# A layer norm shared between ScalarE and VectorE, and a later norm's statistics taken one stage earlier

**Profiler page.** The page is one execution under the profiler, slowest core; times in us unless marked ns, Lnnn a source line. Parts: engine busy times, 40 slices in busy tenths (PEclk is TensorE's granted clock), DMA queues, the critical chain, the costliest instruction groups (busy, mean ns, idle before and its releaser), DMA issues. The chain is left out here.

```text
span 3804.1 us, 80199 instructions
## 1 busy us (share of the span) xinstructions
PE 3143.0 (83%) x29414; PEld 2057.8 (54%) x29414; DVE 2573.2 (68%) x4399; ACT 2013.4 (53%) x4179; POOL 566.0 (15%) x591
## 2 busy tenths in 40 slices
PE   3958699729329996869999999999999999718998
PEld 2932588619229996524444444444444444418998
DVE  5656244577665554488878988888888875375654
ACT  3726244218214442207777777777777767504443
POOL 0310011213024332300000000000000000004442
PEclk7979799859659998959999999999999989858999
DMA  6414777345423332420001000100000000204342
GB/s 219 147 61 134 87 81 81 34 139 177 139 70 101 106 87 62 185 71 10 11 14 26 17 18 11 27 19 18 11 18 11 6 10 2 70 20 135 95 106 42
DMA packets 219630, 254.65 MB, mean 67 GB/s; under 512 B 21856, under 2 KB 181600, under 8 KB 219104
## 3 DMA queue, kind: packets, MB, share of 16 engines
q1 hardware_dynamic: 198368, 221.50, 22.4%
q0 software_dynamic: 20992, 29.42, 3.8%
HBM read 171.86 MB, written 78.97 MB: 66 GB/s over the span
## 5 line engine op out<-in xcount | busy, mean ns | idle before, releaser
L1869 DVE TENSOR_REDUCE attn_pmax<-attn_psS 128x2 f32<-128x1024 f32 (+3 forms) x1152 | 1288.6, 1135 | 211.3 <-PE attn_psS L1763 132.3
L1847 ACT ACTIVATE attn_prob<-attn_psS 128x512 f32<-128x512 f32 (+3 forms) x2304 | 1167.1, 562 | 483.1 <-PE attn_psS L1782 362.0
L1807 PE MATMUL attn_psO<-attn_prob,causal_values 128*17 128x256 f32 (+2 forms) x8464 | 676.2, 392 | 15.4 <-ACT attn_oT L1853 15.3
L1757 PE MATMUL attn_psS<-causal_K,causal_Q 50*128 50x512 f32 (+3 forms) x2304 | 582.6, 500 | 60.9 <-DVE attn_pmax L1869 47.2
L1782 PE MATMUL attn_psS<-causal_Q,causal_K 50*128 50x512 f32 (+3 forms) x2304 | 508.5, 432 | 19.7 <-ACT attn_prob L1847 17.9
L1757 PEld LDWEIGHTS attn_psS<-causal_K,causal_Q 50*128 50x128 f32 x2304 | 231.0, 193 | 515.9 <-issue 337.8
L1782 PEld LDWEIGHTS attn_psS<-causal_Q,causal_K 50*128 50x128 f32 x2304 | 242.9, 189 | 108.4 <-ACT attn_prob L1847 59.6
L1723 POOL MEMSET causal_Q<- 2x1024 f32 x64 | 60.5, 945 | 1497.7 <-PE attn_psS L1788 1453.0
L1807 PEld LDWEIGHTS attn_psO<-attn_prob,causal_values 128*17 128x17 f32 x8464 | 141.7, 95 | 253.4 <-issue 121.8
L2264 DVE TENSOR_TENSOR favor_a<-favor_psA,favor_mask 128x512 f32<-128x512 f32 x128 | 82.4, 686 | 132.5 <-PE favor_psA L2084 132.4
L697 PE MATMUL top_b_x_psG<-top_b_x_aTp,top_b_x_w1p 128*128 128x320 f32 x768 | 134.5, 311 | 3.0 <-DVE top_b_x_w1p L901 3.0
(11 more groups left out here) (658 smaller groups left out, 4934.0 us busy)
## 6 DMA issues: line engine op xcount, KB each, us to landing
x_normed<-in_L_ffn_w SPq DMA_DIRECT2D x32, 1024.0 KB, 6.5
qk_pairs<-causal_split_parts SPq DMA_DIRECT2D x32, 512.0 KB, 2.7
tokens<-x_normed SPq DMA_DIRECT2D x12, 1024.0 KB, 10.0
qk_parts<-favor_split_parts SPq DMA_DIRECT2D x32, 384.0 KB, 2.7
favor_qs<-qk_parts SPq DMA_DIRECT2D x96, 128.0 KB
favor_ks<-qk_parts SPq DMA_DIRECT2D x96, 128.0 KB
causal_Q<-qk_pairs SPq DMA_DIRECT2D x192, 64.0 KB, 2.3
causal_K<-qk_pairs SPq DMA_DIRECT2D x192, 64.0 KB, 2.3
```

Source lines behind the costliest of these rows:

```text
L1757: mm = nc.tensor.matmul(psS[:, banks[b], 0:w], Q[n % QR][stack, p, qt * P:(qt + 1) * P], K[stack, ring, p, 0:w], start=True, stop=c < i, s ...
L1807: mm = nc.tensor.matmul(psO[32 * h:32 * h + DH + 1, q0:q1], V[:, kt, g * G + h, :], prob[:, prob_unit(n, kt) % PR, h, q0:q1], start=first, ...
L1847: nc.scalar.activation(prob[:, k % PR, 2 * p + b, q0:QB], psS[:, banks_of[ev][b], q0:QB], ACT.Exp, scale=DH ** -0.5).then_inc(s.st_done, 1)
L1869: nc.vector.tensor_reduce(pmax[:, n % 2, qt * G + 2 * p:qt * G + 2 * p + 2, c], psS[:, banks_of[ev][0]:banks_of[ev][0] + 2, 0:w], AX.X, AL ...
```

**Starting point.**

- median of 3 runs: 3839.11 us (3817.53 to 3842.03)
- the profiled execution: time, span: 3805.84 us, 3804.1 us
- TensorE's mean granted clock in it: 0.897
- busy over the span: PE 83%, DVE 68%, ACT 53%, POOL 15%
- 430 to 742 us (the linear attention's loop): PE busy 302.04 of 312 us, DVE 153.99, ACT 124.68, POOL 33.48
- 747 to 787 us (its norm): PE 0, DVE 39.67 of 40 us, ACT 0, POOL 26.72
- 3260 to 3290 us (in the causal attention's tail): PE 26.67 of 30 us, DVE 3.06, ACT 22.67
- 3290 to 3304 us (its end): PE 9.33 of 14 us, DVE 4.08, ACT 2.41
- 3304 to 3316 us (start of the last feed-forward): PE 0, DVE 11.58 of 12 us, ACT 1.16, POOL 1.08

**Computes.**

```python
# inside L0_attn: b, s, e = x.shape; its input is _layernorm(x)
attn = num / den[..., None]                      # linear attention
main = attn @ out_w + out_b
res = main + x
mu = jnp.mean(res, axis=-1, keepdims=True)
var = jnp.mean(jnp.square(res - mu), axis=-1, keepdims=True)
return gamma * (res - mu) * jax.lax.rsqrt(var + LN_EPS) + beta

# the whole
x = x + 0.5 * _L0_ffn_ref(_layernorm(x), ...)
x = x + _L0_attn_ref(_layernorm(x), ...)
x = x + 0.5 * _L0_ffn_ref(_layernorm(x), ...)
x = x + 0.5 * _L1_ffn_ref(_layernorm(x), ...)
x = x + _L1_attn_ref(_layernorm(x), ...)
x = x + 0.5 * _L1_ffn_ref(_layernorm(x), ...)
```

**Patch.** The norm behind the linear attention: ScalarE now makes `(x - mean) * rstd` of each tile as one activation with a scale and a bias, the bias `-mean * rstd` being made once for all tiles. VectorE multiplies by the gain and adds to the stream, four tiles to an operation, one group behind. The offset is added to the stream by GpSimd inside the attention's loop, behind the addition of the output's bias. The last router's statistics are made by VectorE in the causal attention: after the last of its maxima, one finished tile at each event of the plan, and the rest at the end.

```diff
 # favor_stage (the linear attention)
+                sp.dma_start(beta[:], beta_dram.partition_broadcast(P)).then_inc(s.w_in, 16)
...
                 def divided(t, j):
                     pool.wait_ge(s.normed, t + 1)
                     nc.gpsimd.tensor_tensor(xb[:, j % 2, :], xb[:, j % 2, :], ob[:], ALU.add).then_inc(s.based, 1)
+                    nc.gpsimd.tensor_tensor(m.x[:, t, :], m.x[:, t, :], beta[:], ALU.add).then_inc(s.x_based, 1)

 # favor_norm_stage
+    YT, YR = 4, 3
+    NY = NT // YT
...
             def _(act):
                 act.wait_ge(s.var_ready, 1)
                 nc.scalar.activation(b.rstd[:], b.t1[:], ACT.Sqrt).then_inc(s.root_ready, 1)
+                act.wait_ge(s.shifted, 1)
+                for g in range(NY):
+                    if g >= YR:
+                        act.wait_ge(s.added, g - YR + 1)
+                    for j in range(YT):
+                        t = g * YT + j
+                        nc.scalar.activation(y[:, g % YR, j, :], m.xn[:, t, :], ACT.Identity, bias=shift[:, t:t + 1],
+                                             scale=b.rstd[:, t:t + 1]).then_inc(s.normed, 1)
...
-            @block.gpsimd
-            def _(pool):
-                pool.wait_ge(s.w_in, 32)
-                with pool.Fori(0, NT // YR) as g:
-                    for j in range(YR):
-                        t = g * YR + j
-                        nc.gpsimd.tensor_tensor(m.x[:, t, :], m.x[:, t, :], beta[:], ALU.add).then_inc(s.based, 1)
...
             def _(dve):
                 norm_statistics(nc, dve, s, m, b, eps=1e-6, gathered=True)
-                dve.wait_ge(s.w_in, 32)
-                dve.sem_inc(s.added, YR)
-                with dve.Fori(0, NT // YR) as g:
-                    for j in range(YR):
...
-                        nc.vector.scalar_tensor_tensor(out=y[:, j, :], in0=m.xn[:, t, :],
-                                                       scalar=b.mean[:, bass.ds(t, 1)], in1=gamma[:],
-                                                       op0=ALU.subtract, op1=ALU.mult).then_inc(s.scaled, 1)
-                    for j in range(YR):
...
-                        nc.vector.scalar_tensor_tensor(out=m.x[:, t, :], in0=y[:, j, :],
-                                                       scalar=b.rstd[:, bass.ds(t, 1)], in1=m.x[:, t, :],
-                                                       op0=ALU.mult, op1=ALU.add).then_inc(s.added, 1)
+                nc.vector.scalar_tensor_tensor(out=shift[:], in0=b.mean[:], scalar=-1.0, in1=b.rstd[:],
+                                               op0=ALU.mult, op1=ALU.mult).then_inc(s.shifted, 1)
+                dve.wait_ge(s.w_in, 16)
+
+                def added(g):
+                    tiles = slice(g * YT, (g + 1) * YT)
+                    dve.wait_ge(s.scaled, g + 1)
+                    nc.vector.tensor_tensor(m.x[:, tiles, :], y[:, g % YR], m.x[:, tiles, :], ALU.add)\
+                        .then_inc(s.added, 1)
+
+                for g in range(NY):
+                    dve.wait_ge(s.normed, (g + 1) * YT)
+                    nc.vector.tensor_tensor(y[:, g % YR], y[:, g % YR], bc(gamma[:].unsqueeze(1), [P, YT, D]), ALU.mult)\
+                        .then_inc(s.scaled, 1)
+                    if g:
+                        added(g - 1)
+                added(NY - 1)

 # attention_stage (the causal attention), VectorE
+                finished = []
+
+                def statistics():
+                    tile, n = finished.pop(0)
+                    dve.wait_ge(s.added, n)
+                    nc.vector.bn_stats(m.x_stats[:, tile, :], m.x[:, tile, :]).then_inc(s.counted, 1)
+
+                for at, ev in enumerate(plan):
+                    if at > last_max and finished:
+                        statistics()
...
                     elif kind == "proj":
...
+                        finished.append((i * TB + t, proj_unit[ev] + 1))
+                while finished:
+                    statistics()

 # route_stage of the last feed-forward, VectorE
+        if gathered:
+            b = b._replace(stats=m.x_stats)
...
-                norm_statistics(nc, dve, s, m, b, arrivals=arrivals)
+                norm_statistics(nc, dve, s, m, b, arrivals=arrivals, gathered=gathered)
```

More of the change, by code:

```diff
@@ L72, in make_constants @@
     m.x = sb("x_stream", [P, NT, D], F32)
+    m.x_stats = sb("x_stats", [P, NT, 6], F32)
     m.ident = sb("ident", [P, P], F32)
@@ L301, in first_hot, with route_stage @@
     link(nc.vector.tensor_tensor(hot, bc(eidx8.unsqueeze(1), full), bc(t1.unsqueeze(2), full), ALU.is_equal))
-def route_stage(nc, m, w, top2, x_in):
+def route_stage(nc, m, w, top2, x_in, gathered):
     K = 2 if top2 else 1
@@ L1054, in _, with ffn @@
                         in1=m.x[:, t, :], op0=ALU.mult, op1=ALU.add).then_inc(s.added, 1)
-def ffn(nc, m, w, top2, x_in=None, sums=None):
+def ffn(nc, m, w, top2, x_in=None, sums=None, gathered=False):
     K, cap = (2, TOP2_CAP) if top2 else (1, SWITCH_CAP)
@@ L1065, in ffn @@
         m.gate = [m.gates[:, k * NT:(k + 1) * NT] for k in range(K)]
-        route_stage(nc, m, w, top2, x_in)
+        route_stage(nc, m, w, top2, x_in, gathered)
         experts_stage(nc, m, w, top2)
@@ L1674, in attention_stage @@
         with stage(nc, name, names + " q_zero s_ready s_used rows_step rows_ready turn_ready turn_out turn_kept st_ready st_done pv_done out_done "
-                                     "o_zero norm_ready rden_done normed back_ready back_done proj_ready added")\
+                                     "o_zero norm_ready rden_done normed back_ready back_done proj_ready added counted")\
                 as (block, s):
@@ L1862, in _ @@
                 nc.vector.memset(psO[:], 0.0).then_inc(s.o_zero, 1)
-                for ev in plan:
+                finished = []
[4 more added lines that the diff above has]
+                for at, ev in enumerate(plan):
                     kind, n = ev[0:2]
+                    if at > last_max and finished:
+                        statistics()
                     if kind == "max":
@@ L1953, with favor_stage @@
 VW = DH + 1
-def favor_stage(nc, m, projT, values, out_w, out_b, stats, out_stats):
+def favor_stage(nc, m, projT, values, out_w, out_b, stats, out_stats, beta_dram):
     name = "favor"
@@ L1991, in favor_stage @@
         ob, xb = sb("ob", [P, D]), sb("xb", [P, 2, D])
+        beta = sb("beta", [P, D])
         mean, rstd = stats
@@ L2007, in _ @@
                 sp.dma_start(wo[:], out_w.rearrange("(k p) n -> p k n", p=P)).then_inc(s.w_in, 16)
+                sp.dma_start(beta[:], beta_dram.partition_broadcast(P)).then_inc(s.w_in, 16)
                 sp.wait_ge(s.moved, 16 * len(K_PART))
-                sp.wait_ge(s.w_in, 16 * 2)
+                sp.wait_ge(s.w_in, 16 * 3)
             @block.gpsimd
@@ L2031, in favor_stage @@
         with stage(nc, name, "in0 in1 f_ready f_exp a_ready a_masked d_ready d_added num_ready v_moved o_out "
-                             "turn_ready inverted divided back_ready back_out proj_ready normed based added stats") as (block, s):
+                             "turn_ready inverted divided back_ready back_out proj_ready normed based x_based added stats") as (block, s):
             stacks_in = (s.in0, s.in1)
@@ L2286, in _, with favor_norm_stage @@
                 statistics(NT - 1)
-def favor_norm_stage(nc, m, gamma_dram, beta_dram, out_stats):
+def favor_norm_stage(nc, m, gamma_dram, out_stats):
     name = "favor_norm"
-    YR = 4
+    YT, YR = 4, 3
+    NY = NT // YT
     with ExitStack() as ctx:
@@ L2297, in favor_norm_stage @@
         b = norm_buffers(nc, ctx, name)._replace(stats=out_stats)
-        gamma, beta, y = sb("gamma", [P, D]), sb("beta", [P, D]), sb("y", [P, YR, D])
-        with stage(nc, name, "w_in stat_step var_ready root_ready scaled based added") as (block, s):
+        gamma, y = sb("gamma", [P, D]), sb("y", [P, YR, YT, D])
+        shift = sb("shift", [P, NT])
+        with stage(nc, name, "w_in stat_step var_ready root_ready shifted normed scaled added") as (block, s):
             @block.sync
@@ L2302, in _ @@
                 sp.dma_start(gamma[:], gamma_dram.partition_broadcast(P)).then_inc(s.w_in, 16)
-                sp.dma_start(beta[:], beta_dram.partition_broadcast(P)).then_inc(s.w_in, 16)
             @block.scalar
@@ L2320, in _ @@
                 norm_statistics(nc, dve, s, m, b, eps=1e-6, gathered=True)
-                dve.wait_ge(s.w_in, 32)
-                dve.sem_inc(s.added, YR)
-                with dve.Fori(0, NT // YR) as g:
-                    for j in range(YR):
-                        t = g * YR + j
-                        dve.wait_ge(s.added, t + 1)
-                        nc.vector.scalar_tensor_tensor(out=y[:, j, :], in0=m.xn[:, t, :],
-                                                       scalar=b.mean[:, bass.ds(t, 1)], in1=gamma[:],
-                                                       op0=ALU.subtract, op1=ALU.mult).then_inc(s.scaled, 1)
```

(19 more changed lines are left out.)

**After the run.** Run time went down by 0.9%.

| | before | after |
|---|---|---|
| median of 20 runs | 3824.54 us (3790.26 to 3851.4) | 3805.35 us (3762.72 to 3841.16) |
| the profiled execution: time, span | 3805.84, 3804.1 us | 3768.0, 3766.3 us |

The ratio of the two is 0.991, with a 95% interval of 0.9881 to 0.9938: some 34 us less (24 to 46), 0.9% of the kernel. The medians, which are 19.2 us apart, are those of all runs; the ratio leaves disturbed runs out, which is why the two differ.

What follows compares the result with a forecast made beforehand. VectorE was taken to bound the norm, each of three places having its own limit; -20 (norm) - 10.5 (router) + 1.5 (attention's tail) + 0.5 (vector load) = -28.5 us, giving 3806 us, range 3784 to 3823.

Steps and rivals of the forecast that it cites:

- The step that missed: Norm behind the linear attention: VectorE's 64 operations, 40.2 us, become 16 of 1.22 us, 19.5 us; 20 us gained.
- the offset's addition costs nothing in the attention's loop: Linear attention's loop: GpSimd's 0.73 us addition fits the 9.9 us tile, two maskings stay at 1.29 us; nothing lost.
- The rival of the forecast: Attention's loop: GpSimd's addition holds it up and slows a masking, 47 us, kernel 3857 us; slower by over 1%: 0.03.
- ScalarE's operation: Norm behind the linear attention: 32 operations of about 0.37 us, ScalarE staying ahead of VectorE after the first group.
- the first group: Norm's start: ScalarE's 1.5 us for four tiles takes the place of the wait for the broadcast vectors.
- VectorE's grouped operations: Norm behind the linear attention: 16 operations of 1,024 columns at 1.22 us each, 19.5 us.
- The statistics: Last feed-forward's router: 10.55 us of statistics go from its start; 1.5 us given back in the causal attention's tail.
- The loading of one more vector: Ahead of the linear attention's loop: one more vector to load costs 0.5 us.
- The base: Whole kernel before: the runs' median of 3839 us is probably on the high side; the profiled run took 3806 us.

**Why the prediction came out right, and which step missed.**

- The total. 28.5 us less were forecast, with 3806 us as the likeliest time. Measured were 3805.35 us, 19.2 us under the median of before, and a ratio of 0.991 (0.9881 to 0.9938), about 34 us less. The stretches that the change touches got 30.6 us shorter in the trace.

- **The main cause is that GpSimd no longer works beside VectorE in the norm behind the linear attention.** That stage went from 46.5 to 25.95 us. With the offset's addition alone moved out of it, and all 64 of VectorE's operations kept, it took 30.3 us: 16.2 of the 20.55 us. With ScalarE's pass and the groups of four already in place, taking the offset out was worth 17.7 us: 43.7 to 25.95. Before, four VectorE operations took 3.45 us while GpSimd added (749.80 to 753.25 us) and 1.58 us once GpSimd had ended (781.85 to 783.43 us). VectorE's work in that stage is the sum of the two: eight groups of four at 3.45 us and eight at 1.58 us are 40.2 us. It wasn't a wait for GpSimd's result: VectorE's first operation on a tile (L2327) doesn't wait for the offset, and was as slow as its second (L2334).

```profile
746.29 27.43 POOL L2316 TENSOR_TENSOR x_stream<-x_stream,favor_norm_beta 128x256 f32 x32 [9.12 <-DMA favor_norm_beta<-in_L_attn_beta]
749.80 3.52 DVE L2334 SCALAR_TENSOR_TENSOR x_stream<-favor_norm_y,favor_norm_rstd,x_stream 128x256 f32 x4
753.25 3.52 DVE L2327 SCALAR_TENSOR_TENSOR favor_norm_y<-x_normed,favor_norm_mean,favor_norm_gamma 128x256 f32<-128x256 f32 x4
...
781.85 1.66 DVE L2334 SCALAR_TENSOR_TENSOR x_stream<-favor_norm_y,favor_norm_rstd,x_stream 128x256 f32 x4
783.43 1.66 DVE L2327 SCALAR_TENSOR_TENSOR favor_norm_y<-x_normed,favor_norm_mean,favor_norm_gamma 128x256 f32<-128x256 f32 x4
```

- The step that missed: the forecast priced the stage by the number of VectorE's operations, 16 of 1.22 us in place of 64, and came to 20 us. The size was right and the cause was not: both prices were read from rows, 40.2 us with the contention in them and 1.22 us for an operation without it, so the total held whatever the reason. With ScalarE's pass and the groups of four but GpSimd's addition left in the stage, it took 43.7 us, 2.8 less than before. With GpSimd gone, ScalarE's pass gave only 1.3 us and the groups of four 3.1 us, as VectorE still goes over all columns twice. The forecast's reason alone would have promised the same 20 us with the offset left in the norm. The slow and quick rows both stood in the trace; the prediction named the slowness, "while GpSimd adds the offset", and then didn't price it.

- That the offset's addition costs nothing in the attention's loop came true: a tile took 9.91 us before and after, two maskings 1.29 us in both, and an addition of GpSimd 0.73 us. Over the whole loop the three traces with the addition took 305.6 to 307.0 us and the three without 305.4 to 310.2. The rival of the forecast, 47 us from a held-up loop, didn't come; its 3857 us don't follow from the forecast's own 3806, which give 3853. The masking reads one operand from PSUM, where TensorE's results lie, and one from SBUF, the main on-chip memory, while both operations of the old norm read two tensors from SBUF. The Trainium skill, page "SBUF — State Buffer", section "Who interferes with whom", says that a VectorE instruction with two SBUF inputs contends with a GpSimd instruction that reads SBUF, and one with at most one SBUF input outside the 2-port modes does not. The traces agree with that rule on both sides: an operation every 0.86 against every 0.396 us in the norm, and 1.29 us either way for two maskings. The kind of operation alone doesn't spare the masking: the grouped operations are of the masking's kind (TENSOR_TENSOR), with two inputs in SBUF, and lasted 1.66 to 1.74 us beside GpSimd and 1.22 us without it. No run here moved an operand between the two memories, so that this is the reason is argued and not shown; what is shown is that the contention is there in the norm and not in the loop.

- ScalarE's operation was taken at 0.37 us, the price of a copy; with a scale and a bias per partition it took 0.585 us, one every 0.5 us. VectorE waited 2.2 us for the first group where 1.5 were forecast, and 0.7 us for the second; ScalarE stayed ahead from the third on. VectorE's grouped operations came every 1.13 us rather than 1.22, as neighbours overlap. The two nearly cancel: 16 x 0.09 = 1.4 us against 0.7 + 0.7 us of waits. For ScalarE's operation, the Trainium skill, page "ScalarE: Activation LUTs", section "What ACT_TABLE_LOAD costs", gives 186 ns, 93 ns for each pointer operand and 0.833 ns a column. By that, an estimate from the page is 186 + 2 x 93 + 0.833 x 256 = 585 ns, and the trace has a median of 585 ns.

- The statistics went as forecast: 10.9 us off the router's start (10.5 forecast) and 0.9 us back in the attention's tail (1.5 forecast), 0.46 of it the last statistic behind the last addition. With the statistics alone moved, the two were 10.9 and 0.9 us again.

- The loading of one more vector ahead of the loop, forecast at 0.5 us, doesn't show: from the load of the output's bias to the loop's first addition on GpSimd it took 43.6 us before (387.5 to 431.1) and 42.2 after (389.1 to 431.3).

- The base: the forecast held that the 3839.11 us of three runs were on the high side, and more runs gave 3824.54 us. The forecast's own base, 3806 + 28.5 = 3834.5 us, was 10 us too high, and its gain 9.3 us more than the 19.2 us between the medians of all runs. The two errors cancel, so that the absolute time came within 1 us is luck.

**What to carry to other kernels.**

Where one instruction comes at two paces in a trace, every 0.86 and every 0.396 us here, ask first which other engine is running during the slow one, and price its removal by itself. An offset on GpSimd isn't free because GpSimd is idle: here it cost 14.8 us beside VectorE operations that read two SBUF tensors, and nothing beside maskings that read PSUM. Handing a pass to a third engine brought only 1.3 us here, where the limiting engine still went over as many columns; count its columns before and after.

**What the runs showed of the hardware that was not expected.**

The causal attention up to its last maximum has the same instructions in all six traces, but took 1572.5 us (the kernel after), 1582.0 (before), 1595.6 (offset alone), 1613.3 (statistics alone), 1613.6 (offset left in the norm) and 1629.9 us (one tile at a time). Windows over that stretch in the kernel after and in the one that works one tile at a time; the columns are the window, its length, busy us of PE, PEld, DVE, ACT and POOL, then the granted TensorE clock as a share of full speed, the DMA share and GB/s:

```profile
1600.90:3173.40 1572.50, 1486.13 (x14717) 655.84 (x14717) 1330.52 (x1342) 1111.32 (x2192) 60.25 (x64) 0.95 0.07 18
```

```profile
1602.50:3232.00 1629.50, 1546.11 (x14711) 671.37 (x14711) 1332.81 (x1342) 1111.45 (x2192) 60.30 (x64) 0.90 0.07 18
```

TensorE is busy 60 us longer at a mean clock of 0.90 instead of 0.95, a different mix of its two levels of 1.2 and 2.4 GHz, while VectorE and ScalarE are within 2.3 us of each other. These 57 us between traces are nearly twice what the change is worth. Between before and after the stretch makes 9.5 us, with TensorE busy 1495.41 and 1486.13 us; less some 2 us the other way in other untouched stretches, this makes the 38 us between the profiled executions out of the 30.6 of the touched stretches. What sets the mix in one execution stays open. For a change of 1% in this kernel, the length of a stage between landmarks says more than the time of a few runs.

The other surprise is that the contention lengthens both sides and grows with the operations: GpSimd's addition lasted 0.90 us beside VectorE's operations of 256 columns and up to 1.71 us beside those of 1,024, but 0.72 to 0.73 us alone or beside the maskings. In the norm of before, 32 of VectorE's 64 operations ran beside GpSimd's 32 additions, and both came every 0.86 us: 0.861 - 0.396 = 0.465 us more for each of the 32 are 14.9 us, the price found above.
